# State-space stage: softplus summed by TensorE, weight casts on VectorE, and new orders around the start of the feed-forward

## The edit

The maximum of the softplus is no longer taken by VectorE: TensorE repeats the delta projection into the bank, adds the absolute value with an identity product, and then adds twice the logarithm, so that the bank holds twice the softplus less a bias, and ScalarE's two exponentials read the bank. Each part's delta has a bank of its own (0 to 3), and b and c use banks 4 and 5. The high halves of the feed-forward weights are made by VectorE, that of the query weights by ScalarE at the end of the stage. Squaring rounds 1, 4 and 5 are scaled and kept by VectorE, the last traces by ScalarE. The order of all engines is new, and the last two parts' output products stand between the first products of the feed-forward. TensorE begins with dummy products.

```diff
-SCALAR_ROUNDS = (0, 1, 4, 5)
+SCALAR_ROUNDS = (0,)
         def ssm_bank(c, m):
-            return bank[3 * (c % 2) + m]
-        def sum_bank(c):
+            return bank[c] if m == 0 else bank[3 + m]
+        def turn_bank(c):
+            return (bank[6], bank[3], bank[2], bank[6])[c]
+        def u_input_bank(c):
             return (bank[4], bank[5], bank[6], bank[4])[c]
...
             sp.wait_ge(SA["res"], CHUNKS)
+            sp.wait_ge(w_lo, 3)
             sp.dma_start(ROPE, rope.rearrange("p (m t) -> p m t", t=T)).then_inc(in_rope, 16)
...
# GpSimd
+            nc.gpsimd.tensor_scalar(ID_TWICE[:, :], ID[:, :], 2.0, None, ALU.mult).then_inc(id_ready, 1)
+            pool.wait_ge(sigma_lam, 1)
+            nc.gpsimd.tensor_tensor(sig[:, 2:4], sig[:, 0:2], quarter[:, :], ALU.pow).then_inc(sigma_root, 1)
             pool.wait_ge(wq_hi, 1)
             nc.gpsimd.tensor_tensor(WQL[:, :, :], WQ[:, 0:4, :], WQH[:, :, :].bitcast(F32), ALU.subtract).then_inc(wq_lo, 1)
-            pool.wait_ge(sigma_lam, 1)
-            nc.gpsimd.tensor_tensor(sig[:, 2:4], sig[:, 0:2], root[:, 0:2], ALU.pow).then_inc(sigma_root, 1)
...
# VectorE
-            def above_zero(c):
-                dve.wait_ge(SA["abs"], c + 1)
-                nc.vector.tensor_scalar(part(1, c), ssm_bank(c, 0), ssc[:, 0:1], 0.0, ALU.add,
-                                        ALU.max).then_inc(SA["delta"], 1)
+            def weights_high(n):
+                hi, full = ((WGH, WG), (WUH, WU), (WDH, WD))[n]
+                dve.wait_ge(in_w[n], 16)
+                nc.vector.tensor_copy(hi[:, :], full[:, :]).then_inc(w_hi, 1)
-            def softplus(c):
-                dve.wait_ge(SA["l"], c + 1)
-                dve.wait_ge(SA["delta"], c + 1)
-                nc.vector.tensor_tensor(part(0, c), part(0, c), part(1, c), ALU.add).then_inc(SA["sp"], 1)
...
+            weights_high(2)
+            bound_squares(0)
             scale_step(4)
-            softplus(2)
-            bound_squares(0)
             discriminant(0)
-            softplus(3)
+            keep_step(4, 1)
             bound_squares(1)
             discriminant(1)
+            keep_step(4, 2)
+            input_gated(0)
             input_gated(1)
+            input_gated(2)
             scale_step(5)
+            decay(0)
+            output_gate(0)
+            keep_step(5, 1)
+            scan(0)
+            output(0)
+            keep_step(5, 2)
+            input_gated(3)
+            decay(1)
+            output_gate(1)
             bound_squares(2)
             discriminant(2)
-            input_gated(2)
-            bound_squares(3)
-            discriminant(3)
-            input_gated(3)
-            decay(0)
-            scan(0)
-            output_gate(0)
-            output(0)
-            decay(1)
-
-            dve.wait_ge(square_kept, ROUNDS * SQUARINGS)
-            nc.vector.tensor_tensor(DIAG[:, :, :], POW[:, :, :], ID2, ALU.mult)
-            link(nc.vector.tensor_tensor(GRAM[:, :, :], POW[:, :, :], GRAM[:, :, :], ALU.mult))
-            nc.vector.tensor_reduce(tr2[:, 0:2], DIAG[:, :, :], AX.X, ALU.add)
-            nc.vector.tensor_reduce(tr2[:, 2:4], GRAM[:, :, :], AX.X, ALU.add).then_inc(trace_part, 1)
             scan(1)
-            output_gate(1)
+            output(1)
...
-            output(1)
-            decay(2)
+            bound_squares(3)
+            discriminant(3)
...
-            scan(2)
+            mixed(1)
+            decay(2)
             output_gate(2)
-            output(2)
-            decay(3)
-            mixed(1)
...
                                 best_weights(0)
+                                if f == 0:
+                                    weights_low(2)
...
             def last_parts(n):
                 if n == 1:
+                    scan(2)
+                if n == 2:
+                    output(2)
+                    decay(3)
+                    output_gate(3)
                     scan(3)
-                    output_gate(3)
+                if n == 3:
                     output(3)
-                if n == 2:
                     mixed(2)
+                if n == 4:
                     mixed(3)
...
# ScalarE: the end of the stage
+            act.wait_ge(in_attn, 80)
+            nc.scalar.copy(WQH[:, :, :], WQ[:, 0:4, :]).then_inc(wq_hi, 1)
...
# TensorE
+            def add_absolute(c):
+                pe.wait_ge(SA["abs"], c + 1)
+                split3(True, ssm_bank(c, 0), WSH[:, 0, :], WSL[:, 0, :], XH[:, c * CHUNK:(c + 1) * CHUNK],
+                       XL[:, c * CHUNK:(c + 1) * CHUNK], stop=False)
+                nc.tensor.matmul(ssm_bank(c, 0), ID[:, :], part(1, c), start=False, stop=False)
+            def softplus_sum(c):
+                pe.wait_ge(SA["l"], c + 1)
+                nc.tensor.matmul(ssm_bank(c, 0), ID_TWICE[:, :], part(0, c), start=False, stop=True).then_inc(SA["sp"], 1)
...
+            pe.wait_ge(ones_ready, 4)
+            spin(9)
             pe.wait_ge(in_spec, 32)
...
                 turn_chunk(0)
+                logits(0)
                 if between:
-                    between()
-                logits(0)
+                    between(0)
...
                         gate(c, k)
                         if k != BOTH:
                             up(c, k)
+                        if n == 0 and between:
+                            between(1)
...
-            pe.wait_ge(w_lo, 3)
-            feed_forward(0, start_of_attention, last_outputs, last_output)
+            pe.wait_ge(w_lo, 2)
+            feed_forward(0, start_of_attention, between=last_outputs)
```

More of the change, by code:

```diff
@@ L176, in build @@
         NA, NF = norm_sems("a"), [norm_sems("f0"), norm_sems("f1")]
-        SA = {n: sem("a_" + n.replace("+", "_plus_").replace("-", "_minus_")) for n in ("pz", "pb", "pc", "pu", "abs", "delta", "tb", "e", "tc", "c-b", "c+b", "c-b2", "c+b2", "l",
+        SA = {n: sem("a_" + n.replace("+", "_plus_").replace("-", "_minus_")) for n in ("pz", "pb", "pc", "pu", "abs", "tb", "e", "tc", "c-b", "c+b", "c-b2", "c+b2", "l",
                                          "sp", "a2", "a", "bu", "d-", "d+", "disc", "log", "root", "sum", "llam", "relu", "inv",
@@ L320, in _ @@
             nc.gpsimd.memset(eps[:, :], EPS).then_inc(ones_ready, 1)
-            pool.wait_ge(ones_ready, 3)
+            nc.gpsimd.memset(quarter[:, :], -0.25).then_inc(ones_ready, 1)
+            pool.wait_ge(ones_ready, 4)
             def deviations(n, first, end):
@@ L332, in _ @@
             deviations(1, 0, CT)
+            deviations(2, CT, 2 * CT)
             pool.wait_ge(ws_hi, 1)
             nc.gpsimd.tensor_tensor(WSL[:, :, :], WS[:, :, :], WSH[:, :, :].bitcast(F32), ALU.subtract).then_inc(ws_lo, 1)
-            for c in range(1, CHUNKS):
-                deviations(c + 1, c * CT, (c + 1) * CT)
+            deviations(3, 2 * CT, 3 * CT)
+            deviations(4, 3 * CT, TILES)
+            pool.wait_ge(in_spec, 32)
+            nc.gpsimd.tensor_scalar(ID_TWICE[:, :], ID[:, :], 2.0, None, ALU.mult).then_inc(id_ready, 1)
+            pool.wait_ge(sigma_lam, 1)
+            nc.gpsimd.tensor_tensor(sig[:, 2:4], sig[:, 0:2], quarter[:, :], ALU.pow).then_inc(sigma_root, 1)
             pool.wait_ge(wq_hi, 1)
             nc.gpsimd.tensor_tensor(WQL[:, :, :], WQ[:, 0:4, :], WQH[:, :, :].bitcast(F32), ALU.subtract).then_inc(wq_lo, 1)
-            pool.wait_ge(sigma_lam, 1)
-            nc.gpsimd.tensor_tensor(sig[:, 2:4], sig[:, 0:2], root[:, 0:2], ALU.pow).then_inc(sigma_root, 1)
             def expert_weights(R, G, c):
@@ L509, in low_turned @@
             def low_turned(c):
-                low(NA, c, bank[6])
+                low(NA, c, turn_bank(c))
             def weights_low(n):
@@ L555, in decay @@
             def decay(c):
+                dve.wait_ge(SA["inv"], c + 1)
+                dve.wait_ge(SA["bu"], c + 1)
+                nc.vector.tensor_tensor(part(1, c), part(2, c), part(4, c), ALU.mult).then_inc(SA["bn"], 1)
                 dve.wait_ge(SA["a"], c + 1)
-                dve.wait_ge(SA["inv"], c + 1)
                 nc.vector.scalar_tensor_tensor(part(0, c), part(0, c), 1.0 - EPS_A, part(4, c), ALU.min,
                                                ALU.mult).then_inc(SA["an"], 1)
-                dve.wait_ge(SA["bu"], c + 1)
-                nc.vector.tensor_tensor(part(1, c), part(1, c), part(4, c), ALU.mult).then_inc(SA["bn"], 1)
                 dve.wait_ge(SA["an"], c + 1)
-                nc.vector.memset(by_batch(part(0, c))[:, :, 0:1], 0.0)
-                link(nc.vector.memset(by_batch(part(2, c))[:, :, 0:1], 0.0))
+                nc.vector.memset(by_batch(part(2, c))[:, :, 0:1], 0.0)
+                link(nc.vector.memset(by_batch(part(0, c))[:, :, 0:1], 0.0))
             def scan(c):
@@ L591, in _ @@
             measured(1)
-            scale_step(0)
+            normalised(0)
             dve.wait_ge(in_ssm, 32)
```

(220 more changed lines are left out.)

59 lines of the change are left out of this document (16 added, 43 removed).

## The computation

```python
# x: 8 batches x 256 steps x 128 channels; u = layernorm(x)
Win_n, Wout_n = W_in / max(sigma(W_in), 1), W_out / max(sigma(W_out), 1)     # largest singular values
delta_raw, b_raw, c_raw = split(u @ Wp.T + bp, 3)
delta = softplus(delta_raw + delta_bias); alpha = softplus(alpha_log)
a = minimum(exp(-delta * alpha), 1 - 1e-4); b = tanh(b_raw); c = tanh(c_raw)
p, r, q = a * a + c * c, b * b, a * b
lam_max = 0.5 * (p + r + sqrt((p - r) ** 2 + 4 * q * q + EPS))
scale = maximum(sqrt(lam_max + EPS), 1.0)
a, b, c = a / scale, b / scale, c / scale
z = scan(z = a * z + b * exp(log_gamma) * (u @ Win_n.T))                     # along the steps
x = x + (c * z_before) @ Wout_n.T
x = x + ffn(layernorm(x))        # router, 8 experts, top 2, and a shared expert
x = x + attention(layernorm(x))  # 16 heads mixed before and after the softmax
x = x + ffn(layernorm(x))
```

## Where the time went without the edit

| | us |
|---|---|
| time, median of 3 (lowest to highest) | 627.88 (627.65 to 628.59) |
| time of the profiled execution | 627.39 |
| span of the profiled execution | 625.6 |
| TensorE busy | 575.5 (92%) |
| VectorE busy | 500.0 (80%) |
| ScalarE busy | 463.3 (74%) |
| GpSimd busy | 348.3 (56%) |
| mean granted TensorE clock | 0.967 |

### One profiled run, no edit

The page is one execution under the profiler, slowest core; times in us unless marked ns, Lnnn a source line. Parts: engine busy times, 40 slices in busy tenths (PEclk is TensorE's granted clock), DMA queues, the critical chain, the costliest instruction groups (busy, mean ns, idle before and its releaser), DMA issues.

```text
span 625.6 us, 11811 instructions
## 1 busy us (share of the span) xinstructions
PE 575.5 (92%) x3194; PEld 489.3 (78%) x3194; DVE 500.0 (80%) x1223; ACT 463.3 (74%) x1164; POOL 348.3 (56%) x454
## 2 busy tenths in 40 slices
PE   4778389999999879999999999999999789999996
PEld 3554376877877759999999999999999558787874
DVE  5687978767778878999999999999888687685764
ACT  3988355866655369999999999999999366667653
POOL 3000238777576486555665566555654067775764
PEclk9989769999999999999999999999999899999998
DMA  9000000000000000000000000000000000000001
GB/s 284 10 0 0 1 35 0 2 1 1 1 1 1 0 2 0 0 2 0 0 0 0 0 0 0 0 0 1 0 2 1 1 1 1 0 18 2 17 1 34
DMA packets 8367, 6.49 MB, mean 10 GB/s; under 512 B 1296, under 2 KB 7696, under 8 KB 8336
## 3 DMA queue, kind: packets, MB, share of 16 engines
q1 hardware_dynamic: 7776, 5.67, 3.0%
q10 hardware_dynamic: 560, 0.46, 0.2%
HBM read 5.07 MB, written 1.05 MB: 10 GB/s over the span
## 4 chain that ended last, share of the span: by engine, by line
PE 80%; DVE 8%; ACT 5%; issue 3%; POOL 2%; DMA 1%; POOLq 0%; ACTq 0%; DVEq 0%
PE PS L1529 17%; PE PS L191 16%; PE PS L192 16%; PE PS L193 16%; PE PS L1549 9%; PE PS L1243 1%; PE PS L1380 1%; DVE FW L470 1%; POOL HL L376 1%; DVE stats L458 1%; DMA ID<-ident 1%; DVE F L570 1%; POOL rs L327 1%; PE PS L1437 1%; PE PS L1488 1%
## 5 line engine op out<-in xcount | busy, mean ns | idle before, releaser
L376 POOL TENSOR_TENSOR HL<-F,HH 128x512 fp32r<-128x512 f32 (+1 forms) x104 | 134.6, 1296 | 59.2 <-ACT HH L1132 58.1
L434 POOL TENSOR_TENSOR F<-F,rz 128x256 f32<-128x256 f32 x128 | 78.9, 617 | 101.7 <-DVE rz L869 101.1
L1529 PE MATMUL PS<-F,FW 128*128 (+1 forms) x512 | 131.3, 380 | 0.3 <-issue 0.3
L1203 ACT ACTIVATE F<-PS,nmax 128x256 f32<-128x256 f32 x256 | 120.6, 484 | 3.0 <-DVE nmax L878 3.0
L873 DVE TENSOR_TENSOR HL<-PS,HH 128x512 fp32r<-128x512 f32 x128 | 88.5, 691 | 23.5 <-ACT HH L1198 21.0
L1125 ACT ACTIVATE F<-PS 128x512 f32<-128x512 f32 (+1 forms) x104 | 62.2, 598 | 54.9 <-PE PS L193 53.6
L743 DVE TENSOR_TENSOR F<-F,PS 128x512 f32<-128x512 f32 x88 | 60.2, 685 | 44.9 <-ACT F L1125 35.6
L191 PE MATMUL PS<-HH,VH 128*128 128x256 f32 x256 | 95.8, 374 | 0.2 <-DVE HL L873 0.2
L1529 PEld LDWEIGHTS PS<-F,FW 128*128 128x128 f32 x512 | 87.6, 190 | 7.3 <-issue 0.5
L878 DVE TENSOR_REDUCE nmax<-PS 128x2 f32<-128x512 f32 x128 | 87.1, 681 | 0.2
L1132 ACT CAST HH<-F 128x512 fp32r<-128x512 f32 (+1 forms) x104 | 64.3, 618 | 27.6 <-DVE F L749 27.0
(11 more groups left out here) (192 smaller groups left out, 1191.9 us busy)
## 6 DMA issues: line engine op xcount, KB each, us to landing
X<-x SPq DMA_DIRECT2D x4, 256.0 KB, 5.5
out<-X SPq DMA_DIRECT2D x4, 256.0 KB, 2.3
FW<-w_gate SPq DMA_DIRECT2D x1, 832.0 KB, 6.7
FW<-w_up SPq DMA_DIRECT2D x1, 832.0 KB, 8.4
FW<-w_down SPq DMA_DIRECT2D x1, 832.0 KB, 10.9
FW<-rope SPq DMA_DIRECT2D x1, 512.0 KB, 3.4
WQ<-w_qkv SPq DMA_DIRECT2D x1, 320.0 KB, 3.8
WS<-w_ssm ACTq DMA_DIRECT2D x1, 256.0 KB, 5.7
```

The source lines that it names most:

```text
L376: nc.gpsimd.tensor_tensor(HL[n % 5][r, :], HF[n % 4][r, :], HH[n % 5][r, :].bitcast(F32), ALU.subtract).then_inc(G["lo"], 1)
L434: nc.gpsimd.tensor_tensor(PN[k][:, T:2 * T], PN[k][:, T:2 * T], rz[k][:, 1:2].broadcast_to([P, T]), ALU.mult).then_inc(SH["pn"], 1)
L1203: last = nc.scalar.activation(PN[k][:, i * T:(i + 1) * T], score_bank(k)[:, i * T:(i + 1) * T], ACT.Exp, bias=nmax[k][:, i:i + 1], accum_o ...
L1529: last = nc.tensor.matmul(score_bank(k)[:, i * T:(i + 1) * T], QP[k][:, i * P:(i + 1) * P], KF[:, bass.ts(x // HEADS, T)], start=True, sto ...
```

## Timing with the edit

The kernel now needs 0.81% less time.

The changed kernel took 623.09 us (median of 4 runs, 622.52 to 623.24), the kernel before beside it 627.96 us (627.65 to 628.59). The ratio is 0.9919, with a 95% interval of 0.9902 to 0.9937: faster by 4.9 us.

A forecast was written before the change was run, and what follows sets the result against it. The start of TensorE's dense stretch was to decide, bounded earlier by ScalarE (20 to 46 us) and VectorE (59 to 84.3). Gains of 4 and about 3 us, less 2 for TensorE, made five: 623.0 us, range 616.5 to 629.0.

The forecast's parts named there:

- TensorE's added products: Ahead of the feed-forward: four repeated projections and eight fp32 identity products, 10 to 19 us of work, taking back 2 us.
- the half clock: TensorE near half clock for the added products: near 4.7 us a part instead of 2.4, gates starting 2 us later.
- ScalarE's relief: From 20 to 46 us, where ScalarE bounds: net some 6.5 us less work, the compressed stretch giving 4 us.
- VectorE was forecast to lose close to 2 us of work: Maxima, additions, traces and one subtraction leave VectorE; casts and squarings come: net close to 2 us less before the feed-forward.
- The strongest way to slower: GpSimd's query-weight low part (1.3 us) just ahead of the feed-forward's deviations: gates 2 us later, 630 us; chance of slower 0.15.
- Starting the feed-forward's first products beside the last two parts: At the feed-forward's start: hides only the logits, two gates and an up product, about 3 us.
- One subtraction of the weights: On VectorE before the feed-forward's start: one subtraction of 1.9 us lost there, moved into the dense stretch after 100 us.

## Looking back

### Why the prediction was right in its sum and wrong in its parts

**The main cause.** The kernel is 4.9 us faster mainly because the softplus left VectorE for TensorE. Of the parts that were undone one by one this costs most. With the softplus alone put back on VectorE the kernel took 628.39 us, a ratio of 1.0028 to the kernel before: the whole gain was gone. Two things are in that. VectorE's eight operations weigh most; in the changed kernel it is busy 22.3 of the 24.1 us from 20 to 44.1 us. And TensorE's added products keep it busy 37.5 of the 40 us from 20 to 60, so that its granted clock stays at 1.00 where it was 0.73 and 0.83 before from 30 to 50 us. With the softplus on VectorE and TensorE's products kept as dummies the time was 626.46 us (ratio 0.9976): between those two kernels only the clock and TensorE's dummies differ, 2.0 us by the spans of the profiled executions and 3.3 by the ratios to the kernel before; VectorE's work is the rest to the changed kernel, 3.1 and 3.6 us. Differences by the ratios are uncertain by 1.3 to 1.9 us each, and a span is that of one execution. The single parts do not add up to the gain: undone one by one, three of them cost 6.8, 3.9 and 2.9 us, and a wait that the change brought in cost 3.2.

The Trainium skill, "TensorE: Matmul & The Clock Gate", section "What's actually happening", says that the low clock is the default and that activity releases it; by that rule more products can make a kernel faster. The trace agrees: 0.65 from 30 to 40 us without the products, 1.00 with the dummies.

**TensorE's added products were forecast as a cost of 2 us. That step failed, in its sign.** The prediction priced them at 10 to 19 us, at full or half clock, and took the half clock for a danger to be added. From 20 to 60 us the clock was 1.00 with them: each of an identity product's two instructions took 591 ns, against 720 ns for such an instruction before. They filled gaps and kept the clock: with the softplus back on VectorE and no such products it was 0.65 from 30 to 40 us and 0.84 from 40 to 50, and dummies in their place gained that kernel 2.0 to 3.3 us. What the real products cost because others wait for them was not measured apart; it is inside the 3.1 and 3.6 us above.

**ScalarE's relief was forecast to give 4 us.** The mechanism holds, though ScalarE's busy time over the whole kernel fell by 5.3 us and not by the 6.5 of the prediction: with the three casts alone put back on ScalarE the kernel took 626.53 us, 3.9 us more by the ratios and 2.4 by the spans, and ScalarE was busy 25.5 of the 26 us from 20 to 46. By the ratios the casts alone, 4.8 of the 9 us of work that were to leave ScalarE, are worth what was forecast for all. Each cast took VectorE 1.02 us, not the 1.2 of the prediction, and ScalarE 1.6. The Trainium skill, "VectorE: DVE Perf Modes", section "Mode 2×_2P — use both read ports for one tensor", says that a copy with one fp32 source in SBUF gives two results per cycle where an operation on two tensors can't; the trace agrees, 1.02 us for the cast against 1.88 for the subtraction of the same width.

**VectorE was forecast to lose close to 2 us of work, with no price of its own.** This is the term that was too small. In the whole kernel its work did not fall (500.0 and 499.5 us). Summed over the windows up to the first residual it fell from 52.5 of 70.65 us to 48.9 of 59.74, of which 1.3 us only moved behind the residual, and its idle time there fell from 18.2 to 10.8. The first residual came 10.9 us earlier, far more than the forecast's sum. Casts and softplus put back one by one give 2.6 and 5.1 us of that, and the dummy products at the start 1.6 us, in an execution that was the slowest of its five. If these simply add, which no run shows, some 1.6 us are left for what was not undone alone: the squaring rounds on VectorE, the banks, the orders, the moved operations. Their share is not shown.

**The strongest way to slower was a real one, and it was counted as a rival instead of a term of the sum.** The rival was that GpSimd makes the low part of the query weights ahead of the deviations (the roots that the feed-forward's first normalisation needs), and that the kernel gets slower. GpSimd did stand at the query weights, and VectorE waited 3.81 us for the deviations. With the deviations alone put ahead of the query weights the kernel took 618.71 us: 3.2 us less by the ratios, 4.7 by the spans. The prediction priced the rival at gates 2 us later and 630 us, beyond the range that it stated, and had all pieces of it: the cast now ended ScalarE's stage, and GpSimd's subtraction stood ahead of the deviations.

**Starting the feed-forward's first products beside the last two parts was forecast at 3 us.** With the output products of these parts put ahead of the first gates again the kernel took 625.26 us: 2.9 us by the ratios, 1.4 by the spans. The direction holds, and the size lies at the forecast or at half of it.

**One subtraction of the weights was counted as gone from the path.** The low half of the down weights (1.88 us) moved behind the first product, and TensorE waits for it there, ahead of the first down product (start, length, operation, and in brackets the idle time before it):

```profile
87.86 0.50 PE L191 MATMUL PS<-HH,WDH 128*128 128x512 f32 x1 [2.15 <-DVE WDL L521]
```

It should have been counted as moved, not as saved. What this wait costs in the end was not tested: the stretch from the first product to the dense part is 1.2 us longer than before.

So the sum of 623.0 against the measured 623.09 is luck, a meeting of errors. More was won ahead of the first residual (10.9 us) than forecast, and 6.2 us were given back behind it: 3.8 us of new idle time on VectorE, mostly the wait for the deviations, 1.3 us of operations moved behind the residual, and 1.2 us between the first product and the dense part, where the late subtraction stands. With the deviations put first, the stretch from the first residual to the first product was 16.9 us long again, against 21.7 and, before the change, 16.6. The low clock from 60 to 80 us, after TensorE's 10 almost empty us, isn't part of the difference: before, it was 0.50 from the first residual to the first product as well.

### What to carry to other kernels

Work that moves onto an engine with gaps can pay twice where that engine's clock depends on its being busy: price TensorE's added products against the granted clock of the stretch, and test with products that nobody reads before calling them a cost. Where an order is changed, follow each engine's first instruction behind the moved block: a helper engine that stands at a late, unimportant input makes the busiest engine wait for an early, important one, and putting two swapped blocks right gave 3.2 us by the ratios and 4.7 by the spans here. Read the gain at marks along the path, since a stage that ends 11 us earlier brought the kernel 5.

### What the runs showed of the hardware

The granted clock of the profile's rows reads 1.00 in the first 15 us of the kernel before and of the one without dummy products, although four 128x128 fp32 instructions took 1.2 us there (at 8.5 us in the kernel before, at 7.8 us without dummies) and 0.71 us at 7.5 us where TensorE had been kept busy by dummies. At the start of a kernel the clock has to be read from the durations of like products, not from that row.

With the softplus on VectorE, the kernel became faster when dummies gave TensorE more work, ratio 0.9976 against 1.0028, and the intervals (0.9964 to 0.9988, 1.0007 to 1.0049) lie apart.
